# A layer's weights fetched and scaled during the layer before it, and its token tiles taken in the order of their completion

### What does this kernel compute?

```python
x = x + attn0(layernorm(x))
x = x + ffn0(layernorm(x))

def attn0(x):                        # b = 4, c = 512, l = 1024
    q = transpose(x, (2, 0, 1))      # for each of 1024 columns: 4 x 512
    scores = einsum('lnc,lmc->lnm', q, q) / sqrt(512)
    msg = einsum('lnm,lmc->lnc', softmax(scores), q)
    return x + transpose(msg, (1, 2, 0))

def ffn0(x):                         # W_base 1024 x 1024, 8 experts of rank 16
    result = x @ W_base.T + b_base
    route_w = top-2-of-8 softmax weights of x @ W_gate.T
    hw = einsum('bnd,erd->bner', x, A) * route_w
    return result + einsum('bner,eor->bno', hw, B)
```

### What was edited?

- The adapter layer's raw weights get a place of their own for all 14 pieces (`place0`), laid over the blocks of `hT` that the first layer no longer reads once block j is done. The first layer's DMA queue loads them during j = 1 to 6 (`LANDS`), and ScalarE squares them during j = 2 to 6 (`SQUARED`).
- After message (7, 0) the first layer takes all sums in one matmul, makes the four scales, normalises and splits the first token tile, and splits the first four weight pieces. The tile's DMA transpose is issued there too.
- Token tile number n of the adapter layer is now `row(n)`: 0, 4, 8, 12, 1, 5, ...
- In the last turn of the adapter layer the fourth tile of the next layer (NT + 3, NT + 2) is normalised and fed before the turn's finish, not after it.
- The sum over the second adapter layer's pieces is one matmul and two reductions instead of a row of matmuls.

```diff
+def row(n):
+    return 4 * (n % 4) + n // 4
...
# in first()
-    hT = ph.sb("hT", [128, KD, 2048])
+    hT = lw.room[:, :].rearrange("p (k n) -> p k n", k=KD)
...
+    LANDS = {1: (0, 1), 2: (2, 3, 4), 3: (5, 6), 4: (7, 8, 9), 5: (10, 11, 12), 6: (13,)}
+    SQUARED = {2: (0, 1), 3: (2, 3, 4), 4: (5, 6), 5: (7, 8, 9), 6: (10, 11, 12, 13)}
...
# pe
             for c in range(4):
                 messages(j, c)
                 side(SIDE_J.get((j, c)))
+                if (j, c) == (7, 0):
+                    w.wait_ge(s_we, 8)
+                    w.wait_ge(s_ones, 1)
+                    lw.pe_totals(e, w, ones, wb[0])
...
# act
+                for n in SQUARED.get(j, ())[c:] if c == 3 else SQUARED.get(j, ())[c:c + 1]:
+                    w.wait_ge(s_we, 8)
+                    lw.act_square(e, w, n)
             if j + 2 < KD:
                 exps(j + 2)
+        for n in range(4):
+            w.wait_ge(s_msg, 28)
+            lw.act_split(e, w, n)
+        feed.act_high(e, w, 0)
...
# dve
                 add(j, c)
+                if (j, c) == (7, 0):
+                    w.wait_ge(s_add, 29)
+                    norm.dve_stats(e, w, N_F0, xb[:, row(0), :])
+                    lw.dve_totals(e, w, wb[0], s_tot)
+                elif (j, c) == (7, 1):
+                    feed.dve_apply(e, w, 0, xb[:, row(0), :])
+                    lw.dve_all_inverses(e, w, 1.0)
+                elif (j, c) == (7, 2):
+                    lw.dve_split(e, w, 0)
...
# pool
+        norm.pool_rstd(e, w, N_F0)
+        w.wait_ge(s_tot, 3)
+        lw.pool_scales(e, half)
+        feed.pool_low(e, w, 0)
...
# sp
         for j in range(KD):
+            for n in LANDS.get(j, ()):
+                w.wait_ge(s_msg, 4 * j)
+                lw.sp_load(e, w, n)
             for c in range(4):
                 side(SIDE_J.get((j, c)))
         for n in range(4):
             w.wait_ge(s_mst[n], 16 * 10)
+        feed.sp_turn(e, w, 0)
...
# in lora_layer0()
-    ORDER = [("s", 0), ("c", 0, 0), ("s", 1), ("c", 1, 0), ("c", 0, 1), ("s", 2), ("w", 0), ("c", 1, 1), ("s", 3), ("w", 1), ("c", 0, 2), ("a", 0),
-             ("c", 1, 2), ("a", 1)]
+    ORDER = [("c", 0, 0), ("c", 1, 0), ("c", 0, 1), ("w", 0), ("c", 1, 1), ("w", 1), ("c", 0, 2), ("a", 0), ("c", 1, 2), ("a", 1)]
...
# act
-        for n in range(2):
-            lw.act_square(e, w, n)
-        feed.act_high(e, w, 0)
-        for n in range(2, 4):
-            lw.act_square(e, w, n)
-        for n in range(4):
-            lw.act_split(e, w, n)
         feed.act_high(e, w, 1)
-        for n in range(4, 8):
-            lw.act_square(e, w, n)
         for n in range(4, 8):
             lw.act_split(e, w, n)
         feed.act_high(e, w, 2)
-        for n in range(8, 12):
-            lw.act_square(e, w, n)
         gate_exp(0)
+        for n in range(8, 10):
+            lw.act_split(e, w, n)
         gate_exp(1)
...
             feed.act_high(e, w, t + 2)
+            if t == NT - 1:
+                feed.act_high(e, w, NT + 2)
             high_w(t)
...
-        feed.act_high(e, w, NT + 2)
...
# dve
             gate(t)
+            if t == NT - 1:
+                stats(NT + 3)
+                apply(NT + 2)
             low_w(t)
...
-        stats(NT + 3)
-        apply(NT + 2)
```

More of the change, by code:

```diff
@@ L121, in __init__, with place_first @@
         self.s_ft = [sem(f"ft{i}") for i in range(4)]
+    def place_first(self, room):
+        self.first = 0
+        self.hb = [room[:, 1024 * i:1024 * i + 1024] for i in range(2)]
+        self.hl = [room[:, 2048 + 1024 * i:3072 + 1024 * i].bitcast(H16) for i in range(2)]
+        self.hT = [room[:, 4096:5120].bitcast(H16).rearrange("p (k c) -> p k c", k=2 * KD)]
     def place(self, ctx, name, side, first, rings):
@@ L126, in sb @@
             return ctx.enter_context(self.nc.sbuf_tensor(f"{name}_{what}", shape, dt, side=side))
[L127 to L130, removed]
+        if first:
+            self.first, self.hb, self.hl, self.hT = first, [], [], []
+        self.hb += [sb(f"h{i}", [128, D]) for i in range(len(self.hb), rings[0])]
+        self.hl += [sb(f"hl{i}", [128, 2 * D], H16) for i in range(len(self.hl), rings[1])]
+        self.hT += [sb(f"hT{i}", [128, 2 * KD, 128], H16) for i in range(len(self.hT), rings[2])]
     def at(self, ring, n):
@@ L218, in layers @@
         with ExitStack() as right:
-            feed.place(right, "N", "right", 0, (3, 3, 4))
-            g["wa"] = SmallWeights(nc, right, a["wa"])
-            lora_layer0(**g)
+            with ExitStack() as both:
+                g["room"] = right.enter_context(nc.sbuf_tensor("N_room", [128, 5120], F, side="right"))
+                feed.place_first(g["room"])
+                lw.place0(lambda name, shape, dt=F: both.enter_context(nc.sbuf_tensor(f"F0_{name}", shape, dt)), a, g["room"])
+                first(**g)
+                feed.place(right, "N", "right", 0, (3, 3, 4))
+                g["wa"] = SmallWeights(nc, right, a["wa"])
+                lora_layer0(**g)
             ow.place_weights(root)
@@ L233, in layers @@
             feed.place(last, "N1", "left", 2 * NT, (1, 2, 3))
-            lw.place(lambda name, shape, dt=F: last.enter_context(nc.sbuf_tensor(f"F1_{name}", shape, dt)), 1, a,
+            lw.place(lambda name, shape, dt=F: last.enter_context(nc.sbuf_tensor(f"F1_{name}", shape, dt)), a,
                      [r[:, 0:784] for r in ow.raw])
@@ L342, in __init__, with place @@
         self.s_inv, self.s_hi, self.s_lo = sem("inv"), sem("hi"), sem("lo")
-    def place(self, room):
-        self.u = [room[:, 1024 * i:1024 * i + 1024].rearrange("p (k n) -> p k n", k=2) for i in range(2)]
-        self.hl = [room[:, 2048 + 1024 * i:3072 + 1024 * i].bitcast(H16).rearrange("p (l k n) -> p l k n", l=2, k=2) for i in range(2)]
+    def place(self, ru, rh):
+        self.u = [ru[:, 1024 * i:1024 * i + 1024].rearrange("p (k n) -> p k n", k=2) for i in range(2)]
+        self.hl = [rh[:, 1024 * i:1024 * i + 1024].bitcast(H16).rearrange("p (l k n) -> p l k n", l=2, k=2) for i in range(2)]
     def col(self, kind, g):
@@ L506, in pe_turned, with first @@
             w.wait_ge(self.s_o[j % 3], 16 * self.G * (1 if j % 3 else 2) + 16 * (j // 3))
-def first(nc, a, wbd, mwd, cst, vec, half, ident, xb, norm, msq, lnr, **_):
+def first(nc, a, wbd, mwd, cst, vec, half, ident, xb, norm, msq, lnr, room, feed, lw, ones, **_):
     ph = Scope(nc, "A")
-    hT = ph.sb("hT", [128, KD, 2048])
+    hT = lw.room[:, :].rearrange("p (k n) -> p k n", k=KD)
     hb = [ph.sb(f"h{i}", [128, D]) for i in range(3)]
@@ L517, in first @@
     wb = [ph.bank(f"w{i}") for i in range(2)]
-    wuk = [ph.sb(f"wuk{i}", [64, 8, 64]) for i in range(2)]
-    wqn = [ph.sb(f"wqn{i}", [64, 8, 256]) for i in range(2)]
+    wqn = [room[0:64, 2048 * i:2048 * i + 2048].rearrange("p (h n) -> p h n", h=8) for i in range(2)]
+    wuk = [room[0:64, 4096 + 512 * i:4608 + 512 * i].rearrange("p (h n) -> p h n", h=8) for i in range(2)]
     wv = ph.sb("wv", [128, NH, 64])
@@ L786, in pool @@
         e.memset(half, -0.5).then_inc(norm.s_half, 1)
+        e.memset(ones[:, :], 1.0).then_inc(s_ones, 1)
         for t in range(3):
@@ L883, in __init__, with place0, pair, place @@
         self.s_sq, self.s_sum, self.s_sc, self.s_inv = sem("sq"), sem("sum"), sem("sc"), sem("inv")
-    def place(self, sb, L, a, raw):
-        self.L, self.a, self.raw = L, a, raw
+    def place0(self, sb, a, room):
+        self.L, self.a, self.ring, self.had, self.again = 0, a, 6, [0] * 6, 0
         self.sb = sb
-        self.had = [3, 3, 2] if L else [0] * len(raw)
-        self.again = self.N * L
+        self.junk = room[:, 1024:1416].bitcast(H16)
+        self.small()
+        self.room = sb("room", [128, 2 * KD * D])
+        at = [0]
+        for c, _ in self.PARTS:
+            at.append(at[-1] + 2 * (CH[c][1] if c < 3 else 256))
+        self.raw = [self.room[:, at[n]:at[n + 1]] for n in range(self.N)]
+        def pair(o, wd):
+            return [self.room[:, o + x * KD * wd // 2:o + (x + 1) * KD * wd // 2].bitcast(H16).rearrange("p (k n) -> p k n", k=KD) for x in range(2)]
+        self.W = [pair(at[-1], CH[0][1]), pair(0, CH[1][1]), pair(at[4], CH[2][1])]
+        o = at[4] + KD * CH[2][1]
+        self.BT = [self.room[:, o + 512 * x:o + 512 * x + 512].bitcast(H16) for x in range(2)]
+        self.w_v = a["w0"].rearrange("(k p) n -> p k n", p=128)
+        self.free = (o + 1024, at[-1] + KD * CH[0][1])
+    def place(self, sb, a, raw):
+        self.L, self.a, self.raw = 1, a, raw
+        self.sb = sb
+        self.ring, self.had, self.again = 3, [3, 3, 2], self.N
         self.W = [self.pair("w", 0)]
         self.junk = sb("junk", [128, 784], H16)
-        self.sq = sb("sq", [128, 16])
-        self.sc = sb("sc", [128, 16])
-        self.w_v = a[f"w{L}"].rearrange("(k p) n -> p k n", p=128)
+        self.small()
+        self.w_v = a["w1"].rearrange("(k p) n -> p k n", p=128)
+    def small(self):
```

(119 more changed lines are left out.)

30 lines of the change are left out of this document (11 added, 19 removed).

### What did one profiled run look like?

How to read it: one execution, slowest core, us unless ns; L and a number is a source line. 1 busy time by engine, 2 the same in 40 slices (tenths; PEclk the granted TensorE clock), 3 DMA queues, 4 the chain that set the end, 5 groups by cost and what they waited for, 6 DMA issues and landing times. The chain is left out here.

```text
span 1711.2 us, 32182 instructions
## 1 busy us (share of the span) xinstructions
PE 1585.0 (93%) x12482; PEld 974.3 (57%) x12482; DVE 1028.6 (60%) x2766; ACT 875.8 (51%) x1670; POOL 810.7 (47%) x702
## 2 busy tenths in 40 slices
PE   5799579999787999999999999979999999999998
PEld 5566345555443577777767777754444444465554
DVE  5699456776477888888888888853110001154433
ACT  4775332222265899999999999972110000021110
POOL 3222324444464588888888888860010000044440
PEclk8899689999898999999999999999999999999999
DMA  9674343454544499999999999998874422133231
GB/s 320 215 247 151 112 114 88 131 148 124 118 92 117 101 189 169 189 189 173 195 202 187 189 181 180 175 194 206 204 178 102 99 51 60 31 84 87 75 87 74
DMA packets 559608, 249.32 MB, mean 146 GB/s; under 512 B 502240, under 2 KB 535008, under 8 KB 559072
## 3 DMA queue, kind: packets, MB, share of 16 engines
q1 hardware_dynamic: 559456, 247.26, 63.2%
HBM read 73.15 MB, written 48.23 MB: 71 GB/s over the span
## 5 line engine op out<-in xcount | busy, mean ns | idle before, releaser
L1844 POOL TENSOR_TENSOR xb<-xb 128x1280 f16<-128x1280 f32 x128 | 335.5, 2621 | 10.0 <-ACT xb L1730 10.0
L1722 ACT ACTIVATE xb<-so,D_sv,qw_c 128x512 f32<-128x512 f32 (+3 forms) x512 | 289.1, 623 | 3.2 <-DVE D_sv L1787 3.1
L1778 DVE TENSOR_REDUCE so<-so 128x1 f32<-128x512 f32 (+3 forms) x512 | 228.1, 492 | 19.3 <-PE so L1674 18.6
L1730 ACT ACTIVATE xb<-xb 128x1280 f16<-128x1280 f32 x128 | 162.6, 1271 | 15.9 <-DMA xb<-xb 12.1
L1665 PE MATMUL so<-kTh,D_QTh 128*128 128x512 f16 (+3 forms) x512 | 153.7, 300 | 9.2 <-ACT xb L1722 9.1
L1969 DVE SCALAR_TENSOR_TENSOR xb<-so,ms_c,xb 128x512 f32<-128x512 f32 x32 | 22.5, 746 | 230.2 <-PE so L50 230.2
L92 POOL TENSOR_SCALAR mv<-mv 128x1 f32<-128x1 f32 x64 | 27.6, 431 | 280.7 <-DVE mv L87 279.7
L1666 PE MATMUL so<-kTl,D_QTh 128*128 128x512 f16 (+3 forms) x512 | 153.4, 300 | 0.0
L1667 PE MATMUL so<-kTh,D_QTl 128*128 128x512 f16 (+3 forms) x512 | 146.7, 300 | 0.0
L168 POOL TENSOR_TENSOR N_hl<-N_h,N_hl 128x1024 f16<-128x1024 f32 x48 | 103.6, 2158 | 88.6 <-ACT N_hl L163 88.5
L1689 PE MATMUL D_t<-vh,xb 128*128 128x65 f16 x1280 | 131.6, 195 | 4.8 <-DMA xb<-xb 3.1
(11 more groups left out here) (248 smaller groups left out, 4223.2 us busy)
## 6 DMA issues: line engine op xcount, KB each, us to landing
A_wo<-in_wo SPq DMA_DIRECT2D x16, 1024.0 KB, 6.2
od<-D_os SPq DMA_DIRECT2D x32, 512.0 KB, 4.5
mwd<-A_mst SPq DMA_DIRECT2D x32, 256.0 KB, 2.4
xd<-xb SPq DMA_DIRECT2D x16, 512.0 KB, 3.9
ow_raw<-mwd SPq DMA_DIRECT2D x16, 512.0 KB, 4.9
xb<-xd SPq DMA_DIRECT2D x16, 512.0 KB, 5.8
out_x<-xb SPq DMA_DIRECT2D x16, 512.0 KB, 3.3
xb<-in_x SPq DMA_DIRECT2D x6, 1024.0 KB, 19.4
```

What stands on the lines that cost most here:

```text
L1722: m = e.activation(p[:, AT[i]:AT[i] + N], Sb[n % 4][:, c:c + N], ACT.Exp, scale=qw.col(qw.NEG, g), bias=s[:, 7 - i:8 - i])
L1730: e.activation(P2[u % 3][:, 0:1280], P[u % 3][:, :], ACT.Copy).then_inc(s_ph, 1)
L1778: m = e.tensor_reduce(minima(u, i), Sb[n % 4][:, c:c + N], AX.X, ALU.min)
L1844: e.tensor_tensor(P2[u % 3][:, 1280:2560], P[u % 3][:, :], P2[u % 3][:, 0:1280], ALU.subtract).then_inc(s_pl, 1)
```

### How long did it take before?

| what | before |
|---|---|
| median of 3 runs | 1713.81 us (1711.97 to 1720.11) |
| the profiled execution's own time | 1713.0 us |
| its span | 1711.2 us |
| TensorE matmuls, busy | 1585.0 us, 93% |
| VectorE, busy | 1028.6 us, 60% |
| ScalarE, busy | 875.8 us, 51% |
| GpSimd, busy | 810.7 us, 47% |
| DMA, mean rate | 146 GB/s |

### What did the forecast say?

The prediction took a chain before TensorE, not TensorE's work, to bound the kernel where the change acts. It summed 1713.8 - 32 - 7 + 4 = 1679 us and predicted 1680 us, between 1672 and 1692.

### Did it help?

Change in run time: -1.5%.

The changed kernel took 1689.36 us (median of 4 runs, 1684.91 to 1691.00), the kernel before 1713.57 us (4 runs, 1711.97 to 1720.11). The ratio is 0.9848 with a 95% interval of 0.9816 to 0.9879: 24 us less. The two profiled executions are 28.1 us apart by span (1711.2 and 1683.1 us), which lies within the spread of single runs.

What follows compares the result with a forecast made beforehand.

Steps and rivals of the forecast that it cites:

- Freed buffers: At the adapter layer's start, ScalarE's squares of weights wait for loads and freed buffers; TensorE waits 28.8 us for the squares.
- The clock of 0.72: In the 72 us stretch at the adapter layer's start, part of 40.4 us of matmuls run at granted clock 0.72.
- Step one: Adapter layer's start: sums leave the stretch, so the second tile ends near 214 us instead of 246, 32 us gained.
- Step two: First layer's end: some 4 us later, as it waits for four splits and the first tile's halves.
- Step three: Adapter layer's end: TensorE idles 10.2 us; with the last feed moved ahead, about 7 us of it go.
- Step four: First layer, 60 to 160 us: fourteen squares of about 1 us join busy ScalarE; 4 us charged.
- Step five: Second adapter layer: its sums cost or save under 1 us.
- the rival it named: First layer: loads and squares hold up ScalarE and VectorE 5 to 6 us per column block, 45 us; near 1720; slower 0.03.

### Why was the prediction right, and where it was wrong?

The forecast was 1680 us, between 1672 and 1692, and faster with 0.94. Measured were 1689.4 us against 1713.6. The direction and the range held; the forecast gain of about 34 us was 24 us by the medians, 28 by the traces. The median lies 2.6 us inside the upper end of the range.

**The main cause of the measured gain is that the weights of the first adapter layer are loaded before that layer begins.** Before, one in-order DMA queue held the weight pieces behind the token tiles' transposes: pieces 6 and 7 were issued 21.6 us into the layer, pieces 8 to 11 after 40 us, and ScalarE sat idle about 18 us of the layer for them. With the squares, sums, scales and weight splits all back in the adapter layer, and only the loads and the first token tile's norm, halves and transpose left ahead of it, the second token tile ended 55.2 us after the first layer's last addition. Before it was 72.7 us, with the whole change 51.4. So 17.5 of the 21.3 us won there come without the early squares and sums, and the third of the four sums of squares began 17.3 us sooner (32.5 instead of 49.8 us after the last addition). That these 17.5 us are the loads' and not the first tile's rests on two things: the first product came only 1.0 us sooner than before in that run, and putting the first tile and the first splits alone back behind the boundary changed the second tile's end by 0.3 us. The 3.8 us of the squares, sums and scales are not waits: TensorE was busy 4.9 us with the 28 one-column products of the sums in that run; in the changed kernel one matmul over all 14 columns takes 0.3 us in the first layer.

The forecast had the chain right: squares that wait for loads. "Freed buffers", which it named beside the loads, were the smaller part: there were six, and those for pieces 6 to 9 had been free for 7 to 24 us when their loads were issued, those for pieces 10 and 11 for about 8 us. The clock of 0.72 that it gave for a part of the matmuls is the mean of the whole stretch.

**Step one: "the end of the second tile near 214 instead of 246: 32 us gained". The mechanism was right, the size was not.** The trace gives 21.3 us between the same points (72.7 to 51.4 us). The sum took the chain off, added 4 us for a low clock and set no other wait; its clause "the splits of chunks 1 and 2 and the second tile's feed should stay just ahead of TensorE" is the one that failed. TensorE waited 4.5 us for the second tile's transpose and 5.5 us for the last two weight pieces. With 3.0 us by which the first layer's additions began later in this run, and 32.5 us of busy matmuls for 27 us' worth (1.5 us more than the 4 charged for the lower clock), they make up the 14 us between 214 and 228.4. The clock fell at each of these waits: a product of 392 columns took 0.33 us before the first and 0.53 us behind it. On average 0.68 was granted in the matmuls before the first wait, 0.90 between the two, 0.76 behind the second. The first wait is the end of a chain that starts at the boundary: VectorE 4.0 us for statistics, one split and the normalising, ScalarE 1.1 us, GpSimd 2.7 us, the transpose 4.4 us. Behind the second stands VectorE, busy 41.4 us in the 52 us from 184 us on. Moving work over the boundary didn't help: with the first tile's norm and the first splits put back behind it the second tile ended after 51.1 us, with the second tile's norm moved ahead of it after 51.0 us, though the layer then began 1.0 and 10.0 us after the last addition, and not 7.5. In the latter case VectorE had 2.4 us less to do in the layer and began there 2.5 us later. With the last two weight pieces split earlier it ended after 49.7 us: the wait of 5.5 us turned into one of 3.1 us for the same engine.

**Step two: the first layer's end "some 4 us later".** It was 6.5 us: the next block starts 7.5 us after the last addition instead of 1.0. ScalarE's four splits come ahead of the tile's upper half, GpSimd's lower half follows, and the boundary also waits until the transpose has been issued (2.05 us). It cost nothing in the end, as the step above shows.

**Step three: "about 7 us" at the layer's end.** The term was 5.0 us. With the early feed alone put back, TensorE's idle time at the second boundary rose from 5.0 to 10.2 us, and the next layer began 260.0 us after the last addition instead of 255.1. The 5.0 us that stay are the rest of the chain: the last additions, and three stores whose issue takes 2.6 us. What moved was the feed of the next layer's third tile and the statistics of its fourth.

**Step four: "I charge 4 us" for squares and loads in the first layer.** It is 0.4 us. The time from its first to its last addition was 91.3 us before and 91.7 after, though ScalarE's work in 100 us of it rose from 72.9 to 80.7 us and the DMA rate from 237 to 282 GB/s. ScalarE had room: half of its own waits for VectorE's softmax went, and VectorE's waits for it there stayed at 3.4, 2.3 and 0.2 us. ScalarE's leading wait from 60 to 160 us, before and after (us in total, times, longest):

```profile
ACT A_pr L654 <- DVE A_ex L719: 15.7, 8, 3.1
```

```profile
ACT A_pr L680 <- DVE A_ex L752: 7.8, 7, 2.0
```

**Step five: "the second layer's sums cost or save under 1 us".** They saved 4.6 us. Before, the 14 partial sums were 28 small f32 products in the middle of a full stream of matmuls. TensorE in the kernel before, windows of us, busy time and granted clock around them:

```profile
1340.00:1358.00 18.00, 18.00 (x85) 1.00 0.68 171
1358.00:1362.00 4.00, 4.00 (x33) 0.92 0.30 56
1362.00:1365.00 3.00, 3.00 (x9) 0.54 1.26 271
1365.00:1370.00 5.00, 5.00 (x25) 1.00 0.03 6
```

and the group in it, from the groups of that stretch (line, operation, count, busy us, mean ns):

```profile
L976 PE MATMUL E_tot<-F_sq,ones 128*128 128x1 f32 x28 | 3.5, 258 | 0.0
```

They take 3.5 us, and right behind them the granted clock is 0.54 on average over 3 us, nearly all at the lower of its two levels (1.2 GHz of 2.4). After the change the same sums are these, in a stretch whose clock stays at 1.00. The products are 3.2 us less, and the 0.46 of 3 us that the clock had taken is 1.4 us, together 4.6 us:

```profile
L1046 PE MATMUL E_tot<-F_sq,ones 128*128 128x14 f32 x2 | 0.3, 219 | 0.0
```

The transfers of 271 GB/s in those 3 us are not what lowered the clock: the changed kernel has the same burst there, at full clock.

```profile
1339.00:1341.00 2.00, 2.00 (x11) 1.00 1.27 259
```

The forecast gave no reason for this term; the 28 products stood in the kernel before. That this edit accounts for the 4.6 us is read from eight traces (320.7 us for the one without it, 316.0 or 316.1 for the seven with it), not from a run of it alone.

**The sum.** By the traces: -21.3 at the start, -5.0 up to the next layer, -4.6 for the later sums, +0.4 for the first layer, +3.0 before the first layer's first addition, where the traces of the same code lie up to 5.5 us apart, and -0.6 elsewhere: -28.1 us. The forecast gain was 11 us too large at the layer's start and 2 us at its end; it was too small by nearly 4 us for a cost that did not come and by 4.6 us for the later sums. The misses cancelled in part, and that the range held owes something to it. Of the rival it named, a first layer held up by 45 us, nothing was seen; its own sum was too large, too, as it counted eight blocks, and loads stand in six of them and squares in five. The order of the token tiles brings nothing: in natural order the second tile ends after 51.2 us instead of 51.4.

### What carries over to other kernels?

When an engine waits for arithmetic that waits for a load, look at the in-order queue that issues the load: here TensorE's waits were booked to squares, and early loads were worth about 17.5 us, the early squares, sums and scales 3.8. After taking such a chain away, price the next one, by the busy time and the order of each engine in the shortened stretch, before the whole idle time is booked as gain. Work moved ahead of a boundary that waits for it moves the boundary: the first tile's norm and splits moved it by 6.5 us, the second tile's by 2.5 us more, and the second tile ended within 0.4 us of the same time in all three kernels.

### What did the runs show of the hardware?

VectorE's normalising instruction (128x1024, f32) takes 0.8 us, but 2.8 us when GpSimd has just begun an addition of two f32 operands. From the timeline of the changed kernel:

```profile
187.69 0.81 DVE L105 TENSOR_SCALAR N_room<-xb,mv 128x1024 f32<-128x1024 f32 x1 [0.75 <-POOL mv L95]
...
212.55 2.35 POOL L1363 TENSOR_TENSOR xb<-xb,F_bias 128x1024 f32<-128x1024 f32 x1
212.69 2.76 DVE L105 TENSOR_SCALAR N_room<-xb,mv 128x1024 f32<-128x1024 f32 x1 [0.90 <-POOL mv L95]
```

GpSimd's instruction ends at 214.90 and VectorE's at 215.45, as if it had done its work only after the other. It happens twice in the stretch that the prediction mis-sized (at 193.3 us too, 2.82 us), about 4 us together on the engine behind TensorE's second wait there. The Trainium skill, page "SBUF — State Buffer", section "Who interferes with whom", says that a VectorE instruction in a two-port mode and a GpSimd instruction take a shared pair of ports as a lock, so that the one that starts second is held for the other's whole length. By that rule, the trace agrees: 2.35 us of GpSimd's work and 0.55 us more; in which mode the instruction ran, the trace does not show. No run here moved the bias addition away from it, so what it costs TensorE stays open.

That 3.5 us of one-column f32 products in a stream without a gap are followed by 3 us at about half clock was not expected either; TensorE counts as busy throughout. It is seen once, in the one trace of the kernel before.
